# Two attention layers on eight cores: in layer 1, four tiles of e a round, denominators from running totals, and row tiles over two chunks

## The chip, the cores and the metric

The kernel runs on all 8 cores of one Trainium2 chip, in two dies of four cores. The cores do not talk to each other: each takes half of one image's pixels as its queries and all of that image's pixels as keys. The metric is the device time in microseconds (us) of the slowest core. Three runs of the kernel before took 623.13, 623.32 and 623.40 us, median 623.32 us. The execution that the profiler recorded took 623.6 us, of which 621.5 us lie between the first and the last instruction of its slowest core.

## The reference

The input x is (4, 256, 64, 64): four images, 256 channels, 4096 pixels each. Two attention blocks follow one another.

```
layer 0:  q, k = Wq x, Wk x (32 rows each), v = Wv x
          x1 = gamma0 * (v @ softmax(q^T k)^T) + x
layer 1:  f, g, h = Wf x1 + bf, Wg x1 + bg, Wh x1 + bh   (32 rows each)
          x0 = h @ softmax(f^T g)^T                      (32 x 4096)
          out = gamma1 * (Wv1 x0 + bv) + x1
```

Softmax runs over the 4096 keys of an image, for each of its 4096 queries. A core computes 2048 queries of each layer, and for layer 1 it needs g and h of all 4096 pixels, so it also carries what layer 0 gives for the other half, in folded form.

## The kernel before, in words

Everything is written out by hand for the five engines, with semaphores; the order of each engine's instructions is the order of the code. Queries are cut into blocks of 512 (`QB`), keys into 32 tiles of 128 rows. A score tile is 128 keys by 512 queries, one bank of PSUM. Its exponential e is computed with the row maximum already subtracted: the (negated) maxima are two extra rows of the queries' operand. So the maximum over all 4096 keys must be known before a block begins. It comes from *row tiles*: 128 queries by 512 keys (one chunk of 8), multiplied on TensorE (`row_tile`, L583, its matmul L606) into the two banks of `mx` and reduced to one column by VectorE (`rowmax`, L1056, instruction L1059).

Layer 0 takes up the first three quarters of the span. Its e is split into a high and a low part, which ScalarE, VectorE and GpSimd share by a table of letters, one for each tile (`SPLITS`); TensorE then multiplies both parts.

Layer 1 starts at about 484 us and has four query blocks of 16 passes each; the document counts its 64 passes w = 0 to 63. A pass covers a *pair* of key tiles. Pass w of TensorE's loop does, in this order: the score matmuls of pair w+5 (`scores1`, L711, L725); row tiles for a later block; the stages planned for this pass; and, where a *group* of pairs ends, the sums of that group (`sums1`, L729). The others' loops have the same passes:

- ScalarE exponentiates both tiles of a pair in one instruction of 1024 columns (`exps1`, L954, instruction L959), out of `st` or `acc_own`, two banks each, by turns, into a ring of 10 pairs.
- `sums1` multiplies 32 columns of h by e. A tile of h fills 32 of the 128 columns of the array, so three tiles of e go side by side (L749, rows 0 to 95 of `acc`), and beside them, in rows 96 to 127, a fourth matmul with a matrix of ones (L755) adds up the denominators. This set of four is called a *round*. The operands are 32-bit floats, which TensorE runs in two passes: a matmul in the code is two instructions in the trace. The groups hold 2 to 5 pairs; the four blocks take 13, 12, 12 and 13 rounds, 50 in all.
- The operand of the ones matmul is made ahead of it: GpSimd adds the two tiles of each pair (L541, 64 of them), and VectorE adds two such sums where a group has three pairs or more (`double`, L1140, L1145, 14 of them).
- At a block's end, ScalarE copies `acc` to `xs` (L974; in block 0, which is summed in two parts with different maxima, VectorE joins them, L1151 and L1156). TensorE turns the 32 rows of denominators (`turn_l`, L770, L775), VectorE inverts them (L1161), TensorE spreads them over the partitions (`spread_l`, L784), VectorE scales (`normalise`, L1169), TensorE multiplies by Wv1 (`widen`, L793, two matmuls), and VectorE adds x1 (`finish`, L1177). In blocks 0 to 2 this lies in the passes of the next block; in block 3 it is the end of the kernel.
- Row tiles in layer 1 use one bank of `mx` each, by turns: 84 of them in passes 0 to 40 (37, 31 and 16 in the first three stretches of 16 passes). In a pass where a group ends, up to two of them come after the group's first round.

The profile calls `st` and the two banks of `rest` by those names; `rest` holds `acc` and `aux`, the bank for everything small. The maximum of block 0 is taken twice (`AGAIN`): once over 7 chunks, and again when the last chunk has come, which is why block 0 has two parts, pairs 0 to 13 and pairs 14 and 15.

## Time and profile before

| | |
|---|---|
| median of 3 runs | 623.32 us |
| profiled execution, device time | 623.6 us |
| its span, slowest core (core 6) | 621.5 us |
| spans of the 8 cores | 617.1 to 621.5 us |
| busy share of the span: TensorE, VectorE, ScalarE, GpSimd | 95%, 72%, 76%, 67% |
| share of the chain that ended last: TensorE, VectorE, ScalarE | 75%, 9%, 8% |
| layer 1, from TensorE's pass 0 to its last round | 484.5 to 612.6 us |

The busy share counts the time in which an instruction of the engine is under way. The matmuls' ends are modelled, and each overlaps the next, so 95% is no measure of how well TensorE is used; the distance from one start to the next is. The profile gives the idle time in front of an instruction together with what ended it, and the chain of waits is followed back from the last instruction to what released each step.

### The profile page before, as it was taken

What the parts mean: (1) busy time and instruction counts of PE and PEld (TensorE: products, weight loads), DVE (VectorE), ACT (ScalarE), POOL (GpSimd) and SP (SyncE); (2) the same over time, 40 slices, a digit from 0 to 9 for tenths busy, and PEclk for the clock granted to TensorE, in tenths of its full rate; (3) what the DMA queues carried; (4) which work ended last, traced back from release to release, by engine and by line L of the source; (5) the groups of instructions that cost most, each with busy time, mean ns of one, the idle gap of its engine ahead of it and who ended that gap; (6) DMA issues with size and microseconds to landing.
All of it is one profiled execution on the core that took longest, in us unless ns stands there. A gap on an engine that the chain in (4) does not pass through costs nothing.

```text
span 621.5 us, 7861 instructions; the slowest of 8 cores (617.1 to 621.5 us)
## 1 busy us (share of the span) xinstructions
PE 589.6 (95%) x2562; PEld 394.7 (63%) x2562; DVE 447.7 (72%) x746; ACT 469.9 (76%) x1003; POOL 418.6 (67%) x346
## 2 busy tenths in 40 slices
PE   8998999999989999998999999999979899999896
PEld 3776777677757777775777777677746434444342
DVE  1887888978686788686878877378568777776422
ACT  2987889998899999788989878967658535454661
POOL 3179997982759687767788757676629618557692
PEclk9997999999999999997999999999999989999999
DMA  8910000000000000000000000000000000000001
GB/s 218 315 71 1 0 1 1 1 0 2 1 0 1 1 2 1 0 2 0 1 1 2 0 2 0 1 0 2 1 1 0 1 1 1 17 18 18 17 18 51
DMA packets 5031, 11.92 MB, mean 19 GB/s; under 512 B 800, under 2 KB 1152, under 8 KB 4480
## 3 DMA queue, kind: packets, MB, share of 16 engines
q1 hardware_dynamic: 4992, 11.44, 6.0%
q8 instruction: 20, 0.33, 0.2%
q14 instruction: 19, 0.16, 0.1%
HBM read 9.34 MB, written 2.10 MB: 18 GB/s over the span
## 4 chain that ended last, share of the span: by engine, by line
PE 75%; DVE 9%; ACT 8%; issue 4%; POOL 2%; DMA 1%; SPq 0%; POOLq 0%; ACTq 0%
PE mx L606 11%; PE acc_own L654 8%; PE st L634 8%; PE acc_own L655 7%; PE rest L749 7%; PE acc_own L656 7%; DVE negmax L1059 5%; PE rest L671 4%; PE rest L672 4%; PE st L725 2%; PE acc_own L725 2%; ACT mx L891 2%; PE st L563 2%; PE acc_own L577 2%; ACT e_t L926 2%
## 5 line engine op out<-in xcount | busy, mean ns | idle before, releaser
L532 POOL TENSOR_TENSOR p_lo<-e_t,p_hi 128x512 fp32r<-128x512 f32 x222 | 284.7, 1301 | 115.3 <-DVE p_hi L1094 77.0
L1059 DVE TENSOR_REDUCE negmax<-mx 128x1 f32<-128x512 f32 (+1 forms) x344 | 236.1, 699 | 110.0 <-PE mx L606 105.0
L891 ACT ACTIVATE mx<-mx,negmax 128x512 f32<-128x512 f32 (+1 forms) x216 | 147.8, 684 | 36.4 <-DVE negmax L1059 34.9
L926 ACT ACTIVATE e_t<-st 128x512 f32<-128x512 f32 x256 | 153.7, 603 | 24.4 <-PE st L634 23.7
L606 PE MATMUL mx<-k_stack,q_stack 96*128 96x512 f32 x336 | 136.4, 424 | 8.3 <-ACT mx L891 6.4
L541 POOL TENSOR_TENSOR s<-e 128x512 f32<-128x512 f32 x64 | 82.2, 1309 | 47.5 <-PE rest L755 45.5
L1094 DVE TENSOR_REDUCE p_hi<-e_t 128x512 fp32r<-128x512 f32 x160 | 108.2, 677 | 5.4 <-ACT e_t L926 5.4
L654 PE MATMUL acc_own<-p_hi,xt_hi 128*128 128x512 f32 x256 | 108.1, 422 | 1.1 <-DVE y L1117 1.0
L634 PE MATMUL st<-q_stack,k_stack 98*128 98x512 f32 x256 | 104.4, 410 | 4.1 <-ACT e_t L926 2.8
L655 PE MATMUL acc_own<-p_hi,xt_lo 128*128 128x512 f32 x256 | 101.8, 398 | 0.0
L656 PE MATMUL acc_own<-p_lo,xt_hi 128*128 128x512 f32 x256 | 101.4, 396 | 0.0
L606 PEld LDWEIGHTS mx<-k_stack,q_stack 96*128 96x128 f32 x336 | 63.0, 190 | 53.7 <-ACT mx L891 19.7
L634 PEld LDWEIGHTS st<-q_stack,k_stack 98*128 98x128 f32 x256 | 48.7, 190 | 22.0 <-ACT e_t L926 9.5
L931 ACT ACTIVATE p_hi<-e_t 128x512 fp32r<-128x512 f32 x95 | 60.6, 638 | 0.1
L654 PEld LDWEIGHTS acc_own<-p_hi,xt_hi 128*128 128x128 f32 x256 | 49.1, 192 | 14.6 <-POOL p_lo L532 3.6
L655 PEld LDWEIGHTS acc_own<-p_hi,xt_lo 128*128 128x128 f32 x256 | 49.4, 193 | 12.5 <-issue 2.2
L656 PEld LDWEIGHTS acc_own<-p_lo,xt_hi 128*128 128x128 f32 x256 | 48.6, 190 | 12.0
L959 ACT ACTIVATE e<-acc_own 128x1024 f32<-128x1024 f32 x32 | 32.8, 1024 | 29.9 <-PE acc_own L725 29.6
L671 PE MATMUL rest<-p_hi,u_st 128*128 128x512 f32 x127 | 54.0, 425 | 0.9 <-DVE y L1121 0.6
L749 PE MATMUL rest<-e,h_st 128*32 128x512 f32 x256 | 50.5, 611 | 0.0
L755 PE MATMUL rest<-s,ones 128*32 128x512 f32 x100 | 50.4, 612 | 0.0
L672 PE MATMUL rest<-p_lo,u_st 128*128 128x512 f32 x127 | 50.2, 395 | 0.0
(137 smaller groups left out, 652.2 us busy)
## 6 DMA issues: line engine op xcount, KB each, us to landing
xt_raw<-in_xt SPq DMA_DIRECT2D x4, 1024.0 KB, 18.1
x_own<-in_x SPq DMA_DIRECT2D x4, 512.0 KB, 10.1
x_oth<-in_x SPq DMA_DIRECT2D x4, 512.0 KB, 10.4
out<-y SPq DMA_DIRECT2D x8, 256.0 KB, 2.5
w_vn_sb<-in_w_vn SPq DMA_DIRECT2D x1, 256.0 KB, 6.3
w_v_sb<-in_w_v SPq DMA_DIRECT2D x1, 256.0 KB, 16.7
w_all_sb<-in_w_all SPq DMA_DIRECT2D x1, 224.0 KB, 2.9
w_fgh_sb<-in_w_fgh SPq DMA_DIRECT2D x1, 96.0 KB, 9.5
```

The lines of the kernel that those rows point to most:

```text
L532: eng.tensor_tensor(p_lo[:, t % RING, :], e_t[:, t % RING, :], p_hi[:, t % RING, :].bitcast(F32), ALU.subtract).then_inc(lo_ok["pool"], 1)
L541: eng.tensor_tensor(s2[:, w % SRING, :], e1[:, w % WRING, 0:QB], e1[:, w % WRING, QB:2 * QB], ALU.add)\
L606: eng.matmul(row_bank(k), qs[0:STACK, block_at * QB + s * P:block_at * QB + (s + 1) * P], keys[0:STACK, at(c)], start=True, stop=True).the ...
L634: eng.matmul(st[:, t % 2, :], ks[0:KROWS, j * P:(j + 1) * P], qs[0:KROWS, at(unit)], start=True, stop=True).then_inc(st_psum, 1)
L654: eng.matmul(acc_own[:, c, :], x_hi, hi, start=(j == 0), stop=False)
L655: eng.matmul(acc_own[:, c, :], x_lo, hi, start=False, stop=False)
L656: mm = eng.matmul(acc_own[:, c, :], x_hi, lo, start=False, stop=(j == KT - 1))
L749: mm = eng.matmul(acc[place * D:(place + 1) * D, 0, :], h_st[:, (2 * v + half) % KT, :], e1[:, v % WRING, half * QB:(half + 1) * QB], star ...
L891: eng.activation(row_bank(k), row_bank(k), ACT.Exp, bias=negmax[:, kind, s, c:c + 1], accum_out=lpart[:, kind, s, c:c + 1]).then_inc(rowsu ...
L926: eng.activation(e_t[:, t % RING, :], st[:, t % 2, :], ACT.Exp).then_inc(exp_ok, 1)
L1059: eng.tensor_reduce(negmax[:, maxima_of(unit), s, c:c + 1], row_bank(k), AX.X if unit != NOWN else AX.XY, ALU.max, negate=True)\
L1094: return eng.tensor_reduce(out, in_, AX.X, ALU.max)
```

## The change

Five things change in layer 1.

1. Every group has two pairs, and a round holds four tiles of e, in all 128 rows of `acc`; the ones matmul is gone. There are 8 rounds a block, 32 in all. `w_o`, `xs` and `x0n` grow from 96 rows to 128.
2. Denominators: for each *part* (block 0 has two parts, the others one), GpSimd keeps one running total of 512 columns and VectorE one of 1024 columns; a table (`BY_DVE`) says which pairs VectorE takes. GpSimd does 19, 0, 19, 17 and 13 adds of 512 columns in the five parts, VectorE 3, 1, 5, 6 and 8 adds of 1024 columns. At a block's end TensorE multiplies each 128 columns of the totals, as the stationary operand, by a single column of ones (`count`, L856 to L861): 12 matmuls a part, 8 in the part without GpSimd. `turn_l` is gone. The first part's count is scaled and added in by VectorE (`lower_l`, `l_both`).
3. The row tiles left for layer 1's passes are done for two chunks at once, two matmuls and one reduction over 1024 columns, by turns in `mx` and in `acc_own`: 40 of these and 4 single ones, with at most one a pass from pass 1 on, save pass 4.
4. So scores no longer have `acc_own` until pass 48: each half of a pair goes to one bank of `st`, and ScalarE exponentiates the halves one by one (512 columns). From pair 48 on it is as before. The ring of e has 11 pairs.
5. In layer 0, 40 of 256 letters of `SPLITS` differ, two layer 1 row tiles stand one step later, and one tile that went through the sums whole (letter w) is split like the others.

```diff
-WRING = 10
-SRING = 6
-SHARE = (2, 4)
-MID = 2
+WRING = 11
+SHARE = (1, 1)
+MID = 1
...
-WROWS = ((0, 9), (9, 23), (23, 41))
+WROWS = ((0, 7), (7, 23), (23, 41))
...
-    cuts = {0: [0, 3, 5, 10, SECOND, NW], NOWN - 1: [0, 3, 6, 8, 10, 14, NW]}.get(i, [0, 4, 6, 9, 12, NW])
+    cuts = {0: [0, 2, 4, 6, 8, 10, 12, SECOND, NW], NOWN - 1: [0, 2, 4, 6, 8, 10, 12, 14, NW]}.get(i, [0, 2, 4, 6, 8, 10, 12, 14, NW])
...
+BY_DVE = [[2, 5, 6, 11], [14, 15], [2, 5, 10, 7, 14, 12], [0, 1, 10, 9, 11, 13, 15], [1, 3, 5, 7, 9, 10, 13, 14, 15]]
...
-    for stage, after in (("turn_l", 0), ("spread_l", 2), ("widen0", 4), ("widen1", 9)):
+    for stage, after in (("count", 1), ("spread_l", 3), ("widen0", 5), ("widen1", 10)):
         plan("wtensor", w + after, stage, unit)
-    for stage, after in (("invert_l", 1), ("normalise", 3), ("finish0", 4), ("finish1", 9)):
+    for stage, after in (("invert_l", 1), ("normalise", 4), ("finish0", 5), ("finish1", 10)):
         plan("wdve", w + after, stage, unit)
...
+    if is_pair(k):
+        return (0, 1) if k % 2 == 0 else (4, 5)
     return (k % 2,)
...
-            for w in range(NOWN * NW):
-                eng.wait_ge(exp1_ok, w + 1)
...
-                eng.tensor_tensor(s2[:, w % SRING, :], e1[:, w % WRING, 0:QB], e1[:, w % WRING, QB:2 * QB], ALU.add)\
-                   .then_inc(s2_ok, 1)
+            for p, n, w in POOL_ADDS:
+                total = total_pool[:, p % 2, :]
+                eng.wait_ge(exp1_ok, exps_done(w))
+                if n == 0:
...
+                    eng.tensor_tensor(total, e1[:, w % WRING, 0:QB], e1[:, w % WRING, QB:2 * QB], ALU.add)\
+                       .then_inc(pool_total_ok, 1)
+                else:
+                    for half in range(2):
+                        eng.wait_ge(pool_total_ok, pool_added(w) - 2 + half)
+                        eng.tensor_tensor(total, total, e1[:, w % WRING, half * QB:(half + 1) * QB], ALU.add)\
+                           .then_inc(pool_total_ok, 1)
...
-                for n in range(0, len(tiles), 3):
-                    for place, (v, half) in enumerate(tiles[n:n + 3]):
+                for n in range(0, len(tiles), 4):
+                    for place, (v, half) in enumerate(tiles[n:n + 4]):
...
-                        mm = eng.matmul(acc[XROWS:P, 0, :], ones[:, :], total, start=(opens and n == 0),
-                                        stop=(closes and n // 3 == len(sums) - 1))
...
+            def count(part):
...
+                for signal, value, total in totals:
+                    eng.wait_ge(signal, value)
+                for s in range(SUB):
+                    for n, (signal, value, total) in enumerate(totals):
+                        mm = eng.matmul(aux[:, 0, s:s + 1], total[:, s * P:(s + 1) * P], ones[:, 0:1],
+                                        start=(n == 0), stop=(n == len(totals) - 1))
+                mm.then_inc(counted, 1)
...
             def exps1(w):
...
+                for half in range(2):
+                    eng.wait_ge(st1_psum, 2 * w + half + 1)
+                    eng.activation(e1[:, w % WRING, half * QB:(half + 1) * QB], st[:, half, :], ACT.Exp)\
+                       .then_inc(exp1_ok, 1)
...
-            def double(w):
...
+            def add_pair(p, n, w):
+                before = BY_DVE[p][0]
+                eng.wait_ge(exp1_ok, exps_done(w))
...
+                total = total_dve[:, p % 2, :]
+                eng.tensor_tensor(total, e1[:, before % WRING, :] if n == 1 else total, e1[:, w % WRING, :], ALU.add)\
+                   .then_inc(dve_total_ok, 1)
```

In VectorE's loop `add_pair` stands where `double` stood: behind the pass's row maxima, ahead of a `maximum` planned for the pass. VectorE adds in passes 5, 6, 11 (part 0), 15 (part 1), 21, 23, 26, 28, 30 (block 1), 33, 41, 42, 43, 45, 47 (block 2) and 51, 53, 55, 57, 58, 61, 62, 63 (block 3).

Two places show how instructions move. The first is TensorE where block 1 ends and block 2 begins (passes 31 to 33). `L725` and `L812` are scores, `L606` and `L685` row tiles, `L749` and `L833` tiles of e times h, `L755` the ones matmul. Before, with the last rounds of the group that ends in pass 31 and then the turning of `xs`:

```order
L749 MATMUL rest<-e,h_st 32x512 x3
L755 MATMUL rest<-s,ones 32x512
L606 MATMUL mx<-k_stack,q_stack 128x512 x2
L749 MATMUL rest<-e,h_st 32x512 x3
L755 MATMUL rest<-s,ones 32x512
L749 MATMUL rest<-e,h_st 32x512 x2
L755 MATMUL rest<-s,ones 32x512
L725 MATMUL acc_own<-q_stack,k_stack 128x512 x2
L606 MATMUL mx<-k_stack,q_stack 128x512 x2
L775 MATMUL rest<-ident,xs 128x32 x4
```

And in the change, from the scores of pass 31 on:

```order
L812 MATMUL st<-q_stack,k_stack 128x512 x2
L833 MATMUL rest<-e,h_st 32x512 x4
L812 MATMUL st<-q_stack,k_stack 128x512 x2
L685 MATMUL mx<-k_stack,q_stack 128x512 x2
L812 MATMUL st<-q_stack,k_stack 128x512 x2
L685 MATMUL acc_own<-k_stack,q_stack 128x512 x2
L860 MATMUL rest<-ones,total_dve 128x1 x2
L860 MATMUL rest<-ones,total_pool 128x1
L860 MATMUL rest<-ones,total_dve 128x1 x2
L860 MATMUL rest<-ones,total_pool 128x1
...
L833 MATMUL rest<-e,h_st 32x512 x4
```

The four transposes of `xs` are replaced by twelve single-column matmuls on the totals, and a group's sums are one round of four tiles.

The second place is VectorE in passes 4 to 9, around the second maximum of block 0 (`again_parts`) and the first of block 1 (`nm_parts`). Before:

```order
L1059 TENSOR_REDUCE negmax<-mx 128x1 x11
L1070 TENSOR_REDUCE again_parts<-negmax 128x4
L1094 TENSOR_REDUCE nm_cols<-again_parts 128x4
L1075 TENSOR_REDUCE again_parts<-nm_cols 128x4
L1077 TENSOR_REDUCE nm_cols<-again_parts 128x4
L1079 TENSOR_TENSOR lower<-again_parts,nm_parts 128x4
L1059 TENSOR_REDUCE negmax<-mx 128x1 x5
L1070 TENSOR_REDUCE nm_parts<-negmax 128x4
```

And in the change, where reductions out of `acc_own` are those over two chunks, as are those out of `mx` other than the four in a row:

```order
L1163 TENSOR_REDUCE negmax<-acc_own 128x1
L1163 TENSOR_REDUCE negmax<-mx 128x1 x4
L1174 TENSOR_REDUCE again_parts<-negmax 128x4
...
L1183 TENSOR_TENSOR lower<-again_parts,nm_parts 128x4
L1163 TENSOR_REDUCE negmax<-mx 128x1
L1252 TENSOR_TENSOR total_dve<-e 128x1024
L1163 TENSOR_REDUCE negmax<-acc_own 128x1
L1252 TENSOR_TENSOR total_dve<-total_dve,e 128x1024
L1174 TENSOR_REDUCE nm_parts<-negmax 128x4
```

The five single reductions between the two maxima have become two wide ones, and two adds of 1024 columns now stand ahead of block 1's maximum.

## Rows read from the trace of the kernel before

**Rows 1.** The page: busy time, share of the span, instructions, by engine.

```profile
PE 589.6 (95%) x2562; PEld 394.7 (63%) x2562; DVE 447.7 (72%) x746; ACT 469.9 (76%) x1003; POOL 418.6 (67%) x346
```

**Rows 2.** Busy time by stretch: the four blocks of layer 1 (stretch, length, engines, clock).

```profile
484.50:526.70 42.20, 38.31 (x181) 16.60 (x179) 30.67 (x53) 20.05 (x24) 21.32 (x18) 0.96 0.00 1
526.70:559.90 33.20, 32.66 (x170) 14.70 (x168) 25.82 (x45) 16.48 (x17) 17.91 (x15) 1.00 0.04 17
559.90:590.90 31.00, 28.73 (x156) 12.04 (x153) 17.31 (x28) 17.07 (x18) 20.98 (x16) 1.00 0.05 17
590.90:612.60 21.70, 21.56 (x127) 8.05 (x124) 5.80 (x7) 11.34 (x12) 18.43 (x14) 1.00 0.07 25
```

**Rows 3.** Chain of waits in pass 19 and after (start us, us, what).

```profile
531.28 0.47 PE st L725 x2
531.75 0.47 PE mx L606 x2
532.22 0.56 PE rest L749 x3
...
533.21 0.66 PE mx L606 x2
...
534.44 0.42 PE rest L749 x3
...
534.87 0.42 PE rest L749 x2
...
536.62 0.86 PE rest L793 x2
```

**Rows 4.** Weight loads on TensorE: timeline (start us, us); last, their group (mean ns).

```profile
16.15 1.99 PEld L577 LDWEIGHTS acc_own<-w_u,x_own 128*128 128x128 f32 x16
...
490.39 0.32 PEld L708 LDWEIGHTS rest<-ident,h_rows 32*128 32x128 f32 x4 [1.77 <-issue]
...
L708 PEld LDWEIGHTS rest<-ident,h_rows 32*128 32x128 f32 x28 | 2.2, 136 | 4.0 <-issue 4.0
```

**Rows 5.** Durations in ns (min/median/max) of VectorE's and GpSimd's instructions, by line.

```profile
L1059 DVE TENSOR_REDUCE negmax<-rest x24: 681/681/1225, 17.1 to 85.7; 128x1 f32<-128x512 f32 x16, 128x1 f32<-128x1024 f32 x8
L1145 DVE TENSOR_TENSOR s<-s x14: 681/688/1757, 491.0 to 607.1; 128x512 f32<-128x512 f32 x14
L541 POOL TENSOR_TENSOR s<-e x64: 1255/1283/1736, 481.0 to 609.4; 128x512 f32<-128x512 f32 x64
```

**Rows 6.** VectorE and GpSimd meeting, from the timeline of each.

```profile
586.32 1.75 DVE L1145 TENSOR_TENSOR s<-s 128x512 f32<-128x512 f32 x1 [4.57 <-POOL s L541]
...
587.48 1.74 POOL L541 TENSOR_TENSOR s<-e 128x512 f32<-128x512 f32 x1
```

**Rows 7.** VectorE in passes 4 and 5, from its timeline.

```profile
494.41 4.54 DVE L1059 TENSOR_REDUCE negmax<-mx 128x1 f32<-128x512 f32 x7 [0.84 <-PE mx L606]
...
502.68 1.23 DVE L1079 TENSOR_TENSOR lower<-again_parts,nm_parts 128x4 f32<-128x4 f32 x1
```

**Rows 8.** ScalarE's exponentials, from the page's groups (busy us, mean ns, idle before).

```profile
L926 ACT ACTIVATE e_t<-st 128x512 f32<-128x512 f32 x256 | 153.7, 603 | 24.4 <-PE st L634 23.7
...
L959 ACT ACTIVATE e<-acc_own 128x1024 f32<-128x1024 f32 x32 | 32.8, 1024 | 29.9 <-PE acc_own L725 29.6
```

**Rows 9.** The end of the kernel, from the timeline of all engines.

```profile
612.68 0.60 ACT L974 ACTIVATE xs<-rest 128x512 f32<-128x512 f32 x1 [3.41 <-PE rest L755]
...
613.86 0.18 DVE L1161 RECIPROCAL l_inv<-rest 128x4 f32<-128x4 f32 x1 [6.03 <-PE rest L775]
...
617.72 0.75 DVE L1177 SCALAR_TENSOR_TENSOR y<-mx,gbo,x_own 128x512 f32<-128x512 f32 x1
```

**Rows 10.** Span and granted TensorE clock of two cores, and one stretch of core 6.

```profile
core 0: 617.8 us, clock 0.994
...
core 6: 621.5 us, clock 0.986
...
495.00:500.00 5.00, 4.35 (x15) 1.25 (x15) 3.95 (x7) 1.30 (x3) 2.40 (x2) 0.84 0.00 0
```

More of the change, by code:

```diff
@@ L94, with exps_done, pool_added, dve_added @@
 FIRST_SUMMED = ENDS[SECOND - 1] + 1
-DOUBLED = [group[2 * d - 2 * (len(group) // 3)] for group in WGROUPS for d in range(len(group) // 3)]
+PARTS = [(0, SECOND), (SECOND, NW)] + [(i * NW, (i + 1) * NW) for i in range(1, NOWN)]
+PARTS_OF = [[0, 1]] + [[i + 1] for i in range(1, NOWN)]
+BY_DVE = [[2, 5, 6, 11], [14, 15], [2, 5, 10, 7, 14, 12], [0, 1, 10, 9, 11, 13, 15], [1, 3, 5, 7, 9, 10, 13, 14, 15]]
+BY_DVE = [sorted(PARTS[p][0] // NW * NW + v for v in pairs) for p, pairs in enumerate(BY_DVE)]
+assert all(len(set(pairs)) == len(pairs) and pairs[-1] < PARTS[p][1] and pairs[0] >= PARTS[p][0] for p, pairs in enumerate(BY_DVE))
+DVE_ADDS = [(p, n, w) for p, pairs in enumerate(BY_DVE) for n, w in enumerate(pairs) if n]
+POOL_ADDS = [(p, n, w) for p, (a, b) in enumerate(PARTS)
+             for n, w in enumerate([w for w in range(a, b) if w not in BY_DVE[p]])]
+assert all(len(pairs) >= 2 for pairs in BY_DVE)
+WIDE_FROM = 3 * NW
+def exps_done(w):
+    return 2 * min(w + 1, WIDE_FROM) + max(w + 1 - WIDE_FROM, 0)
+def pool_added(w):
+    return sum(1 if n == 0 else 2 for p, n, v in POOL_ADDS if v <= w)
+def dve_added(w):
+    p = [w in pairs for pairs in BY_DVE].index(True)
+    last = max(w, BY_DVE[p][1])
+    return sum(v <= last for q, n, v in DVE_ADDS)
 def kind_of(unit):
@@ L211, with in_pairs @@
 early = [row for at in ROWS_AT for row in at]
-left = {unit: [row for row in by_chunk(unit, ARRIVAL) if row not in early] for unit in range(LAYER1 + 1, LAYER1 + NOWN)}
+def in_pairs(unit):
+    chunks = [c for c in ARRIVAL if (unit, 0, c) not in early]
+    return [(unit, s, pair) for pair in zip(chunks[::2], chunks[1::2]) for s in range(SUB)]
 for i, (start, end) in enumerate(WROWS):
-    plan_maximum(LAYER1 + 1 + i, spread(left[LAYER1 + 1 + i], row_slots(start, end), WROWS_AT), "w")
+    plan_maximum(LAYER1 + 1 + i, spread(in_pairs(LAYER1 + 1 + i), row_slots(start, end), WROWS_AT), "w")
 for engine, w, stage in (("wdve", 0, "take_sums"), ("wtensor", 0, "fold1"), ("wact", 0, "g_hi"),
@@ L240, with is_pair, column_of @@
 assert all((unit < LAYER1) == (k < ROWS0) for k, (unit, s, c) in enumerate(ROWS))
+COLUMNS = {}
+for unit, s, c in ROWS:
+    COLUMNS.setdefault((unit, s), []).append(c)
+def is_pair(k):
+    return ROWS[k][0] == NOWN or isinstance(ROWS[k][2], tuple)
+def column_of(k):
+    unit, s, c = ROWS[k]
+    return c if unit < LAYER1 else COLUMNS[unit, s].index(c)
 def banks_of(k):
@@ L262 @@
 BEFORE, LAST_ON_ACC, LAST_ON_AUX = rows_before()
+LAST_ON_OWN = max([k for k in range(len(ROWS)) if 4 in banks_of(k)], default=0)
+assert all(not at for at in WROWS_AT[WIDE_FROM + 1 - AHEAD:])
 def last_row(unit):
     if unit == LAYER1:
-        return max(k for k, row in enumerate(ROWS) if row[0] == unit and row[2] < NBLK - 1)
+        return max(k for k, row in enumerate(ROWS) if row[0] == unit and row[2] != NBLK - 1)
     if unit == AGAIN:
@@ L361, in build, with wide_bank @@
         acc, aux = rest[:, 0:1, :], rest[:, 1:2, :]
-        wide = [st, acc_own]
+        def wide_bank(w):
+            return acc_own if w >= WIDE_FROM and (w - WIDE_FROM) % 2 else st
         banks = [mx[:, 0, :], mx[:, 1, :], acc[:, 0, :], aux[:, 0, :]]
@@ L366, in row_bank @@
             first = banks_of(k)[0]
-            return banks[first] if len(banks_of(k)) == 1 else mx[:, :, :] if first == 0 else rest[:, :, :]
+            if len(banks_of(k)) == 1:
+                return banks[first]
+            return {0: mx, 2: rest, 4: acc_own}[first][:, :, :]
         def values_bank(unit, c):
@@ L862, in _ @@
             last = LAYER1 + NOWN - 1
-            turn_l(last)
+            count_block(last)
             spread_l(last)
@@ L1159, in invert_l @@
                 i = unit - LAYER1
[L1160 to L1162 removed]
+                eng.wait_ge(counted, PARTS_OF[i][-1] + 1)
+                l = aux[:, 0, 0:SUB]
+                if i == 0:
+                    eng.wait_ge(l_first_ok, 1)
+                    eng.tensor_tensor(l_both[:, :], l, l_first[:, :], ALU.add).then_inc(l_both_ok, 1)
+                    eng.wait_ge(l_both_ok, 1)
+                    l = l_both[:, :]
+                eng.reciprocal(l_inv[:, :], l).then_inc(l_inv_ok, 1)
             def normalise(unit):
@@ L1231, in _ @@
                     k += 1
-                if w - 1 in DOUBLED:
-                    double(w - 1)
+                for p, n, v in DVE_ADDS:
+                    if v == w:
+                        add_pair(p, n, v)
                 for _ in range(len(WROWS_AT[w]) - early_rows(w)):
```

136 lines of the change are left out of this document (75 added, 61 removed).

## The prediction

> **What bounds the kernel now.** The page's first table comes first: TensorE is busy 95% of the span, the others 67 to 76% [rows 1]; the reader should take from it only where to look. Next the busy times by stretch, cut at the four blocks of layer 1 [rows 2]. I call them A to D: 42.2, 33.2, 31.0 and 21.7 us. TensorE is busy 32.7 of 33.2 us in B and 21.6 of 21.7 in D, but 38.3 of 42.2 in A, where its clock is also down (0.96). VectorE is at 31 of 42 us in A and 26 of 33 in B, and nearly free in D. So B and D are TensorE's, A is shared, C is in between. Last the chain, for TensorE's true pace [rows 3]: a pair of score or row matmuls is 0.47 us, one pass of a round 0.42 to 0.43, thus 0.855 a round; a round between other matmuls takes 0.56 + 0.42 and the pair behind it 0.66 instead of 0.47, which is 0.33 us for going in and out. A `widen` is 0.86.
>
> With these paces I add up TensorE's work in each block before. A: 16 score pairs 7.5, 37 row tiles 8.7, 13 rounds 11.1, 10 entries 3.3, small things 3.9: 34.5 us. B, C and D come to 31.5, 27.3 and 20.6. Against the walls, 7.7, 1.7, 3.7 and 1.1 us are left as waits.
>
> **The change on TensorE.** 50 rounds become 32: 18 x 0.855 = 15.4 us less. Entries: 33 before (20 groups that stand apart, 13 interrupted for row tiles), 30 after, 1.0 less. Row matmuls stay but for two. Against that stands `count`: 12 matmuls in two passes each, so 24 weight loads of 128 columns with almost nothing to stream. Nothing like it is in the trace. From above: the 64-column matmuls of layer 0, 16 loads in 1.99 us [rows 4], 0.124 each, or 0.12 when the last one's length is not counted whole. From below: the transposes of h_rows, whose loads last 136 ns each but come 4 in 0.32 us [rows 4], so (0.32 - 0.136) / 3 = 0.061. I take 0.12: same data type and weight shape, the same double pass. Then a count is 2.86 us, and 1.9 for the part with 8 matmuls; five of them 13.3, against 4 x 0.4 = 1.6 for the transposes that go. At 0.061 they would be 6.8.
>
> The Trainium skill says in "TensorEngine Tiling (Array Packing)", Instruction Overhead, that a matmul with one column has the latency of one with about 60; rows 4 bear that out only as far as 64 columns go. By "TensorE: Matmul & The Clock Gate", LDWEIGHTS, a load of 128 columns takes 107 ns, and an estimate by that page is 2.6 us a count, 0.3 less than the row gives.
>
> After, TensorE's work is A 32.7, B 28.6, C 26.3, D 19.1: 7.2 us less in sum, if every wait stays. Behind the last round, `xs` no longer has to be copied and turned ahead of the inversion, 612.68 to 613.86 us, 1.2 us [rows 9], but the last count stands there with 2.86 + 0.15: 1.8 more. By TensorE alone: -5.4 us.
>
> **The change on VectorE.** 80 reductions of 512 columns at 0.69 become 40 of 1024 at 1.225 [rows 5]: 55.2 to 49.0 us. The 14 doublings (0.69 each at the median, some far longer) go, and 23 adds of 1024 columns come. Before has none that wide: the add of 512 takes 0.681 alone, and a reduction grows by 0.54 from 512 to 1024, so 1.22 alone. They are not alone. Where an add of VectorE starts while GpSimd adds, it took up to 1.757 us instead of 0.681 [rows 5], and GpSimd's next one then took 1.74 instead of 1.28 [rows 6]: each waits until the other is done, and GpSimd loses 0.45 us to an add of 0.68, so about 0.98 to one of 1.22. VectorE's wait lies between 0 (GpSimd idle) and 1.07 us (it has just begun); GpSimd's adds alone fill some 80% of a block, and its busy rest when VectorE comes is half an add on average, 0.64, of which 0.13 overlap [rows 6]: I take 0.45. So 1.67 an add, 38 us, bounds 28 and 53.
>
> The Trainium skill's "SBUF — State Buffer", Who interferes with whom, states this as an exclusive lock: a VectorE instruction with two SBUF inputs and a GpSimd instruction that reads SBUF block each other for a whole instruction. Rows 6 agree that the second waits, but GpSimd lost 0.45 us, not the full 0.68; by the rule as it stands GpSimd would lose 1.22 an add, 5.5 us more over all.
>
> VectorE's busy time by block, from rows 2 with 37, 31, 16 and 0 reductions and the doublings out and the new ones in: A 30.7 to 33.6, B 25.8 to 28.4, C 17.3 to 22.1, D 5.8 to 15.7 us. GpSimd: an add 1.28 [rows 5] and 0.08 for the wait on its own total, which no row shows (0 to 0.2), 1.36; 19, 19, 17, 13 of them and 0.98 for each add of VectorE is A 29.8, B 30.7, C 29.0, D 25.5. In B to D that is 85 us against TensorE's 74, but it begins a block's pairs as soon as they are exponentiated, five passes (some 9 us) ahead. ScalarE's halves at 0.60 each [rows 8] are 1.2 us a pair instead of 1.02, against 1.2 to 2 us a pass: hidden.
>
> **The three together.** With these durations I walked through the 64 passes, each engine in its own order, noting where TensorE waits.
>
> - A. In pass 4 TensorE waits today for seven reductions in a row [rows 7], with one bank each; now three wide ones and four single stand there with twice the banks and no round in the way, and pass 5 begins 4 us earlier. But the adds of passes 5 and 6 stand ahead of block 1's maximum, behind `lower` (1.23, rows 7), and TensorE needs it in pass 8: 3 us are given back. Counting and shorter rounds: A ends at 524.0 instead of 526.7, -2.7.
> - B. VectorE has five adds among 15 wide reductions and keeps TensorE back in passes 21 (`normalise` behind a reduction) and 29 to 31: 31.8 us instead of 33.2, -1.4.
> - C. One stall of 0.9 us in front of the count of pass 33, whose last add (pass 30) stands behind two reductions; none of the waits of today's passes 42 to 46. 29.0 instead of 31.0, -2.0.
> - D. TensorE ends its rounds in 19.8 instead of 21.7, -1.9. Then it waits: `finish` of pass 58 leaves VectorE about 601.9, and three adds of 1.67 follow, to 607.0, GpSimd ends at 606.0; the rounds were done at 604.6. +2.4. The count after it, +1.8.
>
> Sum -3.8. Half a microsecond more for the clock in that end (below), 0.4 less for the tile that is no longer whole (two passes as in a `widen`, 0.86, become a pair of 0.47, rows 3); for the other letters of the table in layer 0 I take nothing, with 1.5 us to either side. The profiled execution took 623.6 us, 0.3 above the median; -3.7 on the median of 623.32 is 619.6 us.
>
> **Rivals.**
>
> 1. *Counts cost little and nothing waits behind VectorE.* At 0.061 a load the five counts are 6.5 us cheaper; about 5 of them on the path. For it: the trace's short transposes; against: those are not double passes. 614.6 us.
> 2. *Slower: VectorE's adds meet GpSimd every time.* Each add in A, B and D stands ahead of a maximum, a reduction that TensorE waits for, or the end. At the full wait of 1.07 us each costs 0.62 more than I took; 17 of them on the path, 10.5 us, a third of it hidden as in C: 623.32 - 3.7 + 7 = 626.6 us. For it: the longest of the 14 doublings took 1.757 us [rows 5] with GpSimd busy 18 to 21 us a block [rows 2], and it will be busy for most of it; against: where the two alternate, each finds the other near its end, and the median doubling was not held up at all. It decides from 1.89 us an add on (1.67 + 3.7 / 17).
> 3. *Slower too: the clock.* Core 0 is done after 617.8 us at a mean clock of 0.994, core 6 after 621.5 at 0.986 [rows 10]. In A core 6's clock falls (0.84 over 495 to 500 us, rows 10) just after TensorE waited for VectorE in pass 4; 0.96 over 42.2 us [rows 2] is 1.7 us lost. Counts stream next to nothing for 3 us. If all five bring such a fall and A's own goes, that is 4 x 1.7 = 6.8 us: 626.4. For it: the fall in A came where TensorE had little to do; against: C before has 3.7 us of waits at a clock of 1.00 [rows 2].
> 4. *No net change.* The gain in TensorE's rounds is given back by B's and D's waits alone, as in C today: 623 us.
>
> **Chances.** The forecast (617.5 to 622) 0.45; rival 1 and more gain 0.18; rival 4 0.16; rival 2 0.13; rival 3 0.08. What this kernel's measurement can tell from no change is about 0.2%, 1.25 us; so the borders are 622.1 and 624.6 us. Faster: 0.45 + 0.18 and a little of rival 4, 0.65. Same 0.14. Slower 0.21. The range reaches from rival 1 to the near side of rivals 2 and 3, a little wider for layer 0: 613.5 to 626 us; the forecast's own is 617.5 to 622.
>
> **What would show it.** Right: 32 rounds at 0.855; a count near 2.9 us; adds of VectorE between 1.2 and 2.3 us with a mean near 1.7; blocks of about 39.5, 32, 29 and 20 us; a gap between the last round and the last count, ended by VectorE's add. Wrong: a count under 2 us (rival 1), a mean add over 1.9 us with waits of TensorE for reductions in B (rival 2), or a lower clock behind the counts (rival 3). If layer 0 gets shorter or longer by more than 1.5 us, the table of letters was mis-sized.

## The result and the profile after

The changed kernel takes 640.58 us (median of 4 runs, 638.92 to 641.19), the kernel before 623.36 us beside it: a ratio of 1.027, 95% interval 1.0251 to 1.0289. It is 2.7% slower, 21 us above the forecast and outside its range. The profiled execution took 641.19 us, its slowest core (core 5) spans 639.4 us. In one or two executions of experiments 2, 4, 9 and 12 the cores of one die ran slower at a lower clock; times and ratios below leave these out.

The page of the changed kernel: busy time by engine, which answers to [rows 1], and the granted clock of TensorE in 40 slices of 16 us.

```profile
PE 602.8 (94%) x2558; PEld 411.0 (64%) x2558; DVE 469.1 (73%) x719; ACT 473.3 (74%) x1051; POOL 431.5 (67%) x350
...
PEclk9996999999999999999999999999999795998886
```

By the first line nothing has happened: shares as before, TensorE with as many instructions. The second has the news, in its last nine digits: in layer 1 the clock is under 0.9 in six slices. The blocks, in the windows' columns of [rows 2] (the last stretch is the end, from the last round on):

```profile
487.20:529.20 42.00, 38.94 (x179) 19.42 (x178) 32.77 (x39) 21.25 (x40) 23.13 (x18) 0.91 0.00 1
529.20:567.00 37.80, 37.00 (x159) 19.60 (x155) 26.85 (x29) 17.96 (x33) 26.78 (x22) 0.82 0.04 15
567.00:600.40 33.40, 31.86 (x152) 15.05 (x148) 25.41 (x24) 17.48 (x29) 24.46 (x18) 0.90 0.04 16
600.40:622.90 22.50, 22.30 (x122) 10.21 (x118) 13.09 (x12) 11.77 (x14) 17.91 (x11) 0.85 0.07 24
622.90:639.40 16.50, 8.41 (x32) 5.41 (x32) 5.13 (x6) 0.46 (x1) 0.39 (x1) 0.65 0.08 32
```

The clock was 0.96, 1.00, 1.00 and 1.00 in A to D [rows 2]; it is 0.91, 0.82, 0.90 and 0.85 now, and 0.65 in the end. A is as long as before, B 4.6 us longer, C 2.4, D 0.8, though 18 of 50 rounds are gone. Where the clock falls shows in finer windows around the two counts of block 0, and in TensorE's timeline of the same stretch:

```profile
525.30:528.80 3.50, 3.50 (x32) 2.91 (x32) 2.37 (x3) 0.00 (x0) 0.51 (x1) 1.00 0.00 0
528.80:535.60 6.80, 6.80 (x26) 5.46 (x22) 3.14 (x3) 2.17 (x4) 6.21 (x6) 0.50 0.00 0
535.60:542.50 6.90, 6.90 (x24) 4.00 (x23) 2.21 (x4) 2.17 (x4) 5.37 (x5) 0.50 0.00 0
542.50:549.00 6.50, 5.89 (x28) 2.11 (x28) 4.78 (x6) 2.17 (x4) 4.42 (x4) 1.00 0.00 0
```

```profile
525.30 0.61 PE L860 MATMUL rest<-ones,total_dve 128*128 128x1 f32 x4 [0.39 <-DVE y L1262]
...
528.07 1.25 PE L833 MATMUL rest<-e,h_st 128*32 128x512 f32 x8
529.25 1.22 PE L812 MATMUL st<-q_stack,k_stack 98*128 98x512 f32 x2
...
532.84 3.41 PE L860 MATMUL rest<-ones,total_dve 128*128 128x1 f32 x16
```

The first count runs from 525.30 to 528.14 us at the upper level, 2.4 GHz, with no gap in the engine from its first matmul on (0.39 us of waiting stand ahead of it). From 528.80 us, 0.7 us behind it, the clock is at 1.2 GHz, for 13.7 us: a score pair takes 1.22 us, and block 0's second count 3.41 us for 16 matmuls. On this core the clock falls behind the counts of passes 33 and 49 too.

The terms of the sum that did not depend on the clock came out near their size. VectorE's adds, by line (min/median/max in ns), and GpSimd's from the page's groups:

```profile
L1252 DVE TENSOR_TENSOR total_dve<-total_dve,e x18: 1215/1702/2337, 509.1 to 624.5; 128x1024 f32<-128x1024 f32 x18
L1252 DVE TENSOR_TENSOR total_dve<-e x5: 1214/1368/2143, 505.2 to 604.6; 128x1024 f32<-128x1024 f32 x5
...
L623 POOL TENSOR_TENSOR total_pool<-total_pool,e 128x512 f32<-128x512 f32 x64 | 90.0, 1406 | 28.5 <-ACT e L1061 18.6
```

And the end, from TensorE's timeline, to lay beside [rows 9]:

```profile
619.91 2.78 PE L833 MATMUL rest<-e,h_st 128*32 128x512 f32 x24
625.96 0.58 PE L860 MATMUL rest<-ones,total_dve 128*128 128x1 f32 x4 [3.26 <-DVE total_dve L1252]
...
628.11 0.99 PE L860 MATMUL rest<-ones,total_dve 128*128 128x1 f32 x4
...
631.92 2.05 PE L887 MATMUL rest<-x0n,w_o_sb 128*128 128x512 f32 x2 [0.93 <-DVE x0n L1286]
```

Three rounds in 2.78 us, then 3.3 us of waiting for VectorE's last add, then the last count, whose matmuls become slower while it runs, and a `widen` pair at half speed.

### The profile page after: what moved, and what is told of

It is laid out like the page before. It is cut to its first block, busy times and chain, and to the rows that moved or that the text cites. A ratio compares the mean times of both kernels' runs of the same rounds, so it can differ in the third digit from the quotient of the medians.

```text
span 639.4 us, 7879 instructions; the slowest of 8 cores (627.6 to 639.4 us)
## 1 busy us (share of the span) xinstructions
PE 602.8 (94%) x2558; PEld 411.0 (64%) x2558; DVE 469.1 (73%) x719; ACT 473.3 (74%) x1051; POOL 431.5 (67%) x350
## 4 chain that ended last, share of the span: by engine, by line
PE 73%; ACT 9%; DVE 8%; issue 5%; POOL 2%; DMA 2%; SPq 0%; ACTq 0%; POOLq 0%; DVEq 0%
PE mx L691 8%; PE acc_own L739 7%; PE st L719 7%; PE acc_own L740 7%; PE acc_own L741 7%; PE st L812 6%; PE rest L833 5%; PE rest L756 4%; DVE negmax L1163 4%; PE rest L757 3%; ACT mx L985 3%; ACT e_t L1020 2%; PE rest L860 2%; PE st L645 2%; PE mx L685 2%
## 5 line engine op out<-in xcount | busy, mean ns | idle before, releaser
L1163 DVE TENSOR_REDUCE negmax<-mx 128x1 f32<-128x512 f32 (+1 forms) x284 | 208.1, 739 | 93.6 <-PE mx L691 77.6
L985 ACT ACTIVATE mx<-mx,negmax 128x512 f32<-128x512 f32 (+1 forms) x216 | 147.7, 684 | 37.8 <-DVE negmax L1163 36.3
L691 PE MATMUL mx<-k_stack,q_stack 96*128 96x512 f32 x256 | 105.0, 419 | 7.3 <-ACT mx L985 5.5
L719 PE MATMUL st<-q_stack,k_stack 98*128 98x512 f32 x256 | 105.1, 412 | 6.8 <-ACT e_t L1020 5.8
L623 POOL TENSOR_TENSOR total_pool<-total_pool,e 128x512 f32<-128x512 f32 x64 | 90.0, 1406 | 28.5 <-ACT e L1061 18.6
L1061 ACT ACTIVATE e<-st 128x512 f32<-128x512 f32 x96 | 52.1, 594 | 50.8 <-PE st L812 48.5
L691 PEld LDWEIGHTS mx<-k_stack,q_stack 96*128 96x128 f32 x256 | 48.2, 188 | 33.7 <-ACT mx L985 17.1
L719 PEld LDWEIGHTS st<-q_stack,k_stack 98*128 98x128 f32 x256 | 48.7, 191 | 25.6 <-ACT e_t L1020 13.2
L740 PEld LDWEIGHTS acc_own<-p_hi,xt_lo 128*128 128x128 f32 x256 | 49.2, 192 | 12.5 <-issue 2.2
L812 PE MATMUL st<-q_stack,k_stack 98*128 98x512 f32 x112 | 47.9, 495 | 1.7 <-ACT e L1061 1.1
L812 PEld LDWEIGHTS st<-q_stack,k_stack 98*128 98x128 f32 x112 | 21.3, 209 | 37.1 <-ACT e L1061 22.7
```

Of the source, the lines that this page charges most:

```text
L623: eng.tensor_tensor(total, total, e1[:, w % WRING, half * QB:(half + 1) * QB], ALU.add)\
L691: eng.matmul(row_bank(k), qs[0:STACK, block_at * QB + s * P:block_at * QB + (s + 1) * P], keys[0:STACK, at(c)], start=True, stop=True).the ...
L719: eng.matmul(st[:, t % 2, :], ks[0:KROWS, j * P:(j + 1) * P], qs[0:KROWS, at(unit)], start=True, stop=True).then_inc(st_psum, 1)
L740: eng.matmul(acc_own[:, c, :], x_lo, hi, start=False, stop=False)
L812: mm = eng.matmul(wide_bank(w)[:, half, :], ks1[0:KROWS, j * P:(j + 1) * P], qs[0:KROWS, at(i)], start=True, stop=True)
L985: eng.activation(row_bank(k), row_bank(k), ACT.Exp, bias=negmax[:, kind, s, c:c + 1], accum_out=lpart[:, kind, s, c:c + 1]).then_inc(rowsu ...
```

## The experiments

Theory C: the single-column counts bring the clock down, and the lower clock is the loss. Rival S (theory W in the expectations): the new order (waits for ScalarE, VectorE, GpSimd, layer 0) is the loss, and the clock falls because TensorE has less to do. All times are medians; each experiment ran beside runs of the kernel before on the same chip, and a ratio is against those, with its 95% interval. Those medians lie between 622.6 and 623.6 us, so a difference between two experiments can be off by about 1 us.

**1. Counts of 128 columns.** The same weights, in the same number, stream 128 columns of ones instead of one.

```diff
-        ones = sb("ones", [P, D])
+        ones = sb("ones", [P, P])
...
-                        mm = eng.matmul(aux[:, 0, s:s + 1], total[:, s * P:(s + 1) * P], ones[:, 0:1],
+                        mm = eng.matmul(aux[:, 0, s * P:(s + 1) * P], total[:, s * P:(s + 1) * P], ones[:, :],
```

> The changed kernel with one thing different: count multiplies the totals by 128 columns of ones instead of 1 (the result is read from the first of each 128). Theory C (the clock): a stretch of single-column matmuls lets TensorE's clock fall, five times in layer 1, and all else went about as forecast. Then a count takes as long as before (pitch 0.11 to 0.13 us, the weight load sets it), the clock stays at the upper level behind the counts of passes 15, 17, 33 and 49, and the time falls from 640.6 to 620 to 625 us. Theory W (waits): the clock falls because TensorE stands still for the adds of VectorE and GpSimd, and the counts are innocent. Then the falls stay and the time is 636 to 643 us.

630.1 us, ratio 1.0116 (1.0094 to 1.0138): 10.5 us less for more work, or 9.6 us by the ratios. That is 6 us below rival S's range and 5 us above the one expected of theory C. The blocks and the end of core 5, in windows:

```profile
487.47:529.38 41.91, 38.85 (x180) 19.39 (x179) 32.80 (x39) 21.22 (x40) 22.98 (x18) 0.92 0.00 1
529.38:562.23 32.85, 31.90 (x159) 15.41 (x155) 27.25 (x30) 17.97 (x33) 29.35 (x22) 1.00 0.05 17
562.23:593.19 30.96, 29.36 (x153) 13.62 (x149) 24.49 (x23) 17.53 (x29) 24.61 (x17) 1.00 0.05 17
593.19:612.30 19.11, 19.11 (x122) 9.06 (x118) 13.69 (x11) 11.61 (x13) 18.00 (x11) 1.00 0.08 29
612.30:628.20 15.90, 7.03 (x36) 5.13 (x32) 6.10 (x6) 0.60 (x1) 2.60 (x2) 0.89 0.09 33
```

B, C and D are at a clock of 1.00 again; 4.9, 2.4 and 3.4 us of the changed kernel's B, C and D are gone. A count at the upper level takes as long as before: the matmuls start 0.112 us apart, against 0.113. Theory C holds for about 10 us; some 7 us above the kernel before remain.

**2 and 3. The same stretch in the kernel before.** Five times 12 matmuls on data that nobody reads, with one column and with 128, where the denominators are turned and the decay is spread.

```diff
+            def stretch():
+                for _ in range(12):
+                    eng.matmul(aux[:, 0, 2 * P:2 * P + 1], w_v_sb[:, 0, 0:P], ones[:, 0:1], start=True, stop=True)
```

> The kernel before, with 12 single-column matmuls on constant weights added at the five places where the change has its counts (ahead of the decay's transposes in pass 14, and of the four turnings of the sums); their results are not used. Theory C: 5 x 2.7 us of added work and a fall of the clock behind most of them, 1.7 to 6 us each in a stretch that TensorE sets: 623.4 + 13.5 + 7 to 20 = 644 to 657 us, mean clock of the slowest core under 0.97. Theory W: only the added work, 634 to 638 us, clock 0.985 as before.

> The same stretches in the kernel before, but with 128 columns to stream each. Theory C: the same added work, 5 x 2.7 to 3.2 us, and no fall: 636 to 640 us, clock about 0.985. Theory W: 634 to 640 us too, and no difference to the run with single columns.

One column: 649.42 us, ratio 1.0425 (1.0404 to 1.0445). 128 columns: 636.96 us, ratio 1.0227 (1.0207 to 1.0247). Both are in the ranges that theory C gave. The work alone costs some 14 us, single columns 12.5 us on top, 2.5 us a stretch. Windows of the slowest core, first with one column, then with 128:

```profile
520.00:560.00 40.00, 39.91 (x196) 22.79 (x194) 22.73 (x41) 14.32 (x16) 18.35 (x15) 0.83 0.02 8
560.00:600.00 40.00, 37.93 (x204) 17.73 (x200) 22.78 (x40) 18.91 (x21) 22.41 (x19) 0.96 0.06 20
600.00:634.00 34.00, 32.53 (x190) 14.81 (x191) 7.91 (x8) 14.84 (x17) 20.31 (x16) 0.94 0.04 16
```

```profile
520.00:560.00 40.00, 39.39 (x223) 21.30 (x217) 26.72 (x46) 16.98 (x18) 21.12 (x17) 1.00 0.04 14
560.00:600.00 40.00, 37.58 (x216) 17.55 (x215) 20.47 (x33) 20.71 (x23) 24.07 (x20) 1.00 0.04 14
600.00:634.00 34.00, 28.87 (x176) 13.71 (x174) 8.59 (x11) 10.31 (x11) 15.90 (x13) 1.00 0.09 31
```

Here the order of the other engines is the kernel before's, so rival S can't explain the 0.83. TensorE is 39.91 of 40 us busy at that clock: it is not lack of instructions either. It holds for all cores: with one column the clock is 0.50 to 0.77 in the 7 us behind each of the 40 stretches (five on each of eight cores), with 128 it is 0.99 or 1.00 behind 39 of them.

**4. Layer 0 as before**, in the changed kernel.

```diff
-Q_STACKS = ((22, 25, 28), (70, 73, 76), (134, 137, 140))
+Q_STACKS = ((22, 25, 28), (70, 73, 76), (134, 136, 140))
...
-            a, b = (12, 27) if own else (7, 23)
+            a, b = (11, 27) if own else (7, 23)
```

> The changed kernel with layer 0's table of letters, two of its row slots, one copy step and one stage's pass as they were before; layer 1 as changed. If the new table costs layer 0 about 3 us (layer 1 began at 487.2 instead of 484.2 us on core 5), the time falls to 637 to 639 us, and the fall of the clock at about 459 us goes. If that fall was only brought by the slowest core's luck, the time stays at 640 to 641 us.

639.30 us, ratio 1.0257 (1.0226 to 1.0288): 1.3 us less, within the intervals of both. Part 5 of the change is at most a small part of the loss. It does bring one fall of the clock of its own: over 440 to 482 us, the end of layer 0, four cores of the changed kernel (1, 3, 5 and 6) have 0.96, and all eight of this run and of the kernel before 1.00. On core 5 it comes where TensorE has waited 2.10 us for VectorE's `x_own`.

**5 and 6. Row tiles where no group ends.** With 128 columns, what is left? By line, the score matmuls of experiment 1 (core 5) with their weight loads, and what ended the idle time in front of them (us, times):

```profile
  ACT e L1061: 25.0, 51
  issue: 11.9, 16
  ACT e L1057: 6.1, 9
```

In the kernel before, the exponentials ended 6.8 us of such idle time, in 11 times. Most of the 25.0 us is not lost: 23.8 of them are idle time of the weight loads, under which earlier matmuls run, and only 1.1 us are TensorE's own. What is lost hides in the busy time, as two passes of block B show:

```profile
534.82 0.74 PE L812 MATMUL st<-q_stack,k_stack 98*128 98x512 f32 x2
535.39 0.63 PE L685 MATMUL acc_own<-k_stack,q_stack 96*128 96x512 f32 x2
536.09 0.99 PE L812 MATMUL st<-q_stack,k_stack 98*128 98x512 f32 x2
536.91 0.63 PE L685 MATMUL mx<-k_stack,q_stack 96*128 96x512 f32 x2
```

A pass without a round takes 1.27 us, and the two banks of `st` can't come back so fast (score, two halves of 0.6 us, one behind the other); so the next row tile starts 0.82 us behind its scores instead of 0.57. Eight such passes a block make some 2 us, an estimate from these rows. The pass with the round then takes 2.38. So:

```diff
-SHARE = (1, 1)
+SHARE = (2, 0)
```

> The changed kernel with two edits: the counts multiply by 128 columns of ones instead of one (630.1 us by itself), and layer 1's wide row tiles stand two in each pass in which no group of rounds ends and none in the others (before this edit one in each). Theory: with 128 columns what is left against the kernel before is mostly a wait of TensorE for ScalarE. A pass without rounds takes 1.27 us, so the two score banks come round too fast (PE st waits for e 23.8 us in 47 times, against 3.7 before), while the passes with rounds are 2.38 us long and leave ScalarE idle. With the row tiles in the short passes both are near 1.8 us: 3 to 5 us less in blocks B and C, 625 to 627 us. Rival: the blocks are as long as VectorE's and GpSimd's adds make them, and the wait for the scores only moves: 629 to 632 us.

> The run before it (128 columns of ones, row tiles in the passes without rounds), and layer 0's numbers (the table of letters, the stacks of queries, the start of the row tiles) as they were in the kernel before. Theory: layer 0 of the change is 1.1 us longer in the median (639.5 against 640.6 when this alone is undone), so 1 to 2 us less than the run beside it. Rival: the clock falls in layer 0 on some cores whatever the table, so no difference over 0.5 us.

634.86 us, ratio 1.0169 (1.0133 to 1.0205), and 630.60, 1.0114 (1.0091 to 1.0137), with layer 0 as before on top. Run 5 is slower than experiment 1 and than its rival's range, run 6 is level with experiment 1: nothing is gained, as the rival had it. On core 0 an undisturbed couple of passes fell from 1.27 + 2.38 to 1.51 + 1.68 us, as the theory has it, but TensorE now waits elsewhere. TensorE's waits in block C of core 0:

```profile
PE rest L887 <- DVE x0n L1286: 2.1, 1, 2.1
PE rest L887 <- ACT q_stack L1003: 1.2, 1, 1.2
PE rest L860 <- DVE total_dve L1252: 0.8, 1, 0.8
```

TensorE comes to the first `widen` earlier than `normalise` has its x0n. What the 4.3 us between runs 5 and 6 are, more than either expectation, is not clear: the fall in layer 0's end (0.96 on five cores of run 5, none of run 6) is a part, but three cores of run 5 have a low clock in B and C that the other five lack.

**9. VectorE's adds made narrow**, in experiment 1: 18 of the 23 take 8 columns, so the denominators lack the rest of those sums.

```diff
-                eng.tensor_tensor(total, e1[:, before % WRING, :] if n == 1 else total, e1[:, w % WRING, :], ALU.add)\
-                   .then_inc(dve_total_ok, 1)
+                if n == 1:
+                    eng.scalar_tensor_tensor(total, e1[:, before % WRING, :], ones[:, 0:1], e1[:, w % WRING, :],
+                                             ALU.add, ALU.add).then_inc(dve_total_ok, 1)
+                else:
+                    eng.tensor_tensor(total[:, 0:8], total[:, 0:8], e1[:, w % WRING, 0:8], ALU.add)\
+                       .then_inc(dve_total_ok, 1)
```

> The changed kernel with 128 columns of ones in the counts (630.1 us by itself), and 18 of VectorE's 23 adds take 8 columns instead of 1024 (the sum over those pairs is left out of the denominators; the first add of each part stays whole and adds a constant, so that nothing becomes zero). Theory: the adds cost what they hold up. At the end TensorE waits 4 us for three of them: that wait goes but for GpSimd's last add, 3 to 4 us less. In blocks A to C they stand ahead of reductions and of the x0n for which TensorE waits: another 2 to 4 us. So 622 to 625. Rival: A to C are held by ScalarE's exponentials and the score banks alone, the adds cost only the end: 626 to 627.

623.43 us, ratio 1.0013 (0.9993 to 1.0032): 6.7 us less than experiment 1. By stretch, core 3:

```profile
486.02:528.04 42.02, 38.88 (x179) 19.39 (x178) 31.04 (x39) 21.21 (x40) 22.43 (x18) 0.92 0.00 1
528.04:560.90 32.86, 31.90 (x158) 15.41 (x155) 24.91 (x30) 17.97 (x33) 26.94 (x22) 1.00 0.04 17
560.90:591.86 30.96, 29.36 (x153) 13.62 (x149) 15.39 (x22) 17.52 (x29) 22.83 (x18) 1.00 0.05 17
```

A, B and C are as long to 0.1 us. So the adds cost nothing there, against the theory of that run, whose number came out all the same; the end is 5.3 us shorter (10.6 us instead of 15.9), as neither the wait (3.9 us) nor the falling clock in the last count (4.2 us instead of 2.9) is left. The other 1.4 us are layer 1's earlier start on this core. GpSimd's adds took 1.31 instead of 1.47 us: 68 x 0.16 / 18, each add of VectorE costs GpSimd 0.6 us.

**10. Row tiles and exponentials as before**, with 128 columns: parts 3 and 4 of the change undone.

```diff
-SHARE = (1, 1)
+SHARE = (2, 2)
...
-WROWS = ((0, 7), (7, 23), (23, 41))
+WROWS = ((0, 8), (8, 24), (24, 41))
...
-WIDE_FROM = 3 * NW
+WIDE_FROM = 0
...
-    return [(unit, s, pair) for pair in zip(chunks[::2], chunks[1::2]) for s in range(SUB)]
+    return [row for row in by_chunk(unit, ARRIVAL) if row not in early]
```

> The changed kernel with 128 columns of ones in the counts (630.1 us by itself), and the row tiles and exponentials of layer 1 as in the kernel before: row tiles over one chunk, two in a pass, each with its own reduction, and the scores of pair after pair in two double banks with one exponential of 1024 columns each. Theory: the waits of TensorE for single score banks (0.5 us in each pass without rounds) go, but VectorE gets its 40 reductions back as 80, 6 us more work, in blocks in which it is already 26 of 33 us busy: blocks B and C together 2 us shorter to 2 us longer, 628 to 632 us. Rival: the halved exponentials are the reason why B and C gained nothing, and VectorE has room: both blocks 2 us shorter each, 625 to 627.

636.81 us, ratio 1.0215 (1.0197 to 1.0232), 6.7 us slower than experiment 1 and beyond both expectations. TensorE's waits in layer 1, fastest core (us, times, longest):

```profile
PE mx L689 <- DVE negmax L1161: 4.0, 7, 1.3
PE rest L858 <- DVE total_dve L1250: 3.9, 1, 3.9
```

With 80 reductions VectorE is late for the row tiles, and B takes 37.9 us there instead of 32.9, at a clock of 0.96. Parts 3 and 4 together are worth their price; the wait of the halves is the smaller evil.

**7 and 8. The end.** Run 7 is run 6, with the last pair's e multiplied by the ones on TensorE; run 8 puts the ones in as weights in blocks 1 to 3, so that no spreading is needed, and inverts 512 columns.

```diff
+BY_PE = [NOWN * NW - 1]
...
+                    terms = [(exp1_ok, 0, e1[:, w, half * QB:(half + 1) * QB]) for half in range(2)] + totals[::-1]
```

> The run with 128 columns, balanced row tiles and the old layer 0, and the last pair of the last block is added by neither VectorE nor GpSimd: TensorE multiplies the two halves of its e by the ones itself, ahead of the totals, which come in the order of GpSimd's, then VectorE's. Theory: at the end TensorE waits 4 us for VectorE's last adds at a falling clock and the count then takes 4.2 us instead of 2.8; with one add of 2.1 us less on VectorE and 1.8 us of TensorE's own counting in the gap it takes 2 to 4 us off. Rival: GpSimd ends only 1.4 us earlier than VectorE and takes the add's place as the last, so under 1 us.

```diff
+                        mm = eng.matmul(aux[:, 0, :], ones[:, :], total, start=(n == 0 and part < NOWN),
+                                        stop=(n == len(totals) - 1))
...
+                    eng.reciprocal(l_wide[:, :], aux[:, 0, :]).then_inc(l_inv_ok, 1)
```

> The run before it, and in blocks 1 to 3 the counts take a matrix of 128 x 128 ones as weights and stream the totals, 512 columns in two passes each, so that the denominators stand in every partition: no transposes behind the reciprocal, which VectorE then takes of 128x512 instead of 128x4. Theory: three totals at 0.86 are 2.6 us, as a count of single columns, but the chain behind the last count loses the spreading (0.37 + 0.75 us): 1 us less than the run beside it if the wide reciprocal costs about as much as another 512-column operation of VectorE (0.68). Rival: a reciprocal is slower by column than other operations (only the 128x4 one, 0.18 us, is in the traces); at four times 0.68 the tail and each block are 2 us longer, and the run is 2 to 6 us slower than the one beside it.

628.39 us, ratio 1.0083 (1.0057 to 1.0109), 2.2 us less than run 6, at the near edge of what was expected. And 633.79, 1.0170 (1.0141 to 1.0198), 5.4 more than run 7, as the rival had it, for this line of VectorE's (busy us, mean ns); TensorE's waits for x0n grew with it, from 5.2 us (run 7, core 6) to 11.1 (run 8, core 5):

```profile
L1287 DVE RECIPROCAL l_wide<-rest 128x512 f32<-128x512 f32 x3 | 10.1, 3353 | 5.7 <-PE rest L866 5.7
```

A reciprocal of 512 columns is five times a reduction of them.

**11 and 12. The small steps moved.** Run 11 is run 7 with block 0's late row tiles in pass 5, the steps at a block's end one pass later where TensorE waited for them, and the last row tiles earlier. Run 12 gives TensorE two pairs of the last block and VectorE one of GpSimd's.

```diff
-spread(by_chunk(LAYER1, ARRIVAL[-1:]), [4, 4], WROWS_AT)
+spread(by_chunk(LAYER1, ARRIVAL[-1:]), [5, 5], WROWS_AT)
...
-    for stage, after in (("count", 1), ("spread_l", 3), ("widen0", 5), ("widen1", 10)):
+    late = int(w == NW)
+    for stage, after in (("count", 1 + late), ("spread_l", 3 + late), ("widen0", 6 + late), ("widen1", 10)):
```

> The run in which TensorE counts the last pair itself (128 columns, balanced row tiles, old layer 0; 628.4 us), with the places of layer 1's small steps moved: the four late row tiles of block 0 a pass later, block 0's first count, count, spreading and normalising a pass later, each first widening a pass later, and the row tiles of the last block end two passes earlier. Theory: those are the steps at which TensorE waits in that run (1.7 us for block 0's lowered sums, 2.1 us for x0n in B and in C, 1.2 us for the maximum of the last block): 3 to 6 us less, 622 to 625. Rival: VectorE is late by a fixed amount of work and the waits move on to the next step: 627 to 629.

```diff
-BY_PE = [NOWN * NW - 1]
+BY_PE = [NOWN * NW - 2, NOWN * NW - 1]
```

> The run with the moved steps (623.45 us, as long as the kernel before), and in the last block TensorE counts the last two pairs of e itself instead of one, and VectorE takes one pair of GpSimd's. In that run TensorE waited 3.6 us for GpSimd's last add (606.3 us), VectorE was done at 603.9, and the count then ran at a falling clock: 5.5 us for what takes 2.8. Theory: TensorE's own counting fills the gap to 604.6, GpSimd is done two adds earlier at 603.6, VectorE as before; no wait, no fall, the count ends at 607.4 instead of 611.9: 3 to 4.5 us less, 619 to 620.5, faster than the kernel before. Rival: VectorE's later start on its own pairs (its adds meet GpSimd's) takes the wait's place: 621.5 to 623.

Run 11: 623.45 us, ratio 0.9993 (0.9981 to 1.0005), 4.9 less than run 7 and level with the kernel before. Run 12: 619.46 us, ratio 0.9929 (0.9901 to 0.9957), 0.7% faster than the kernel before. Both are in the ranges that their theories gave. TensorE's timeline at the end of run 12, core 5:

```profile
601.03 2.78 PE L835 MATMUL rest<-e,h_st 128*32 128x512 f32 x24
603.74 3.84 PE L865 MATMUL rest<-ones,e 128*128 128x128 f32 x32
607.42 1.06 PE L865 MATMUL rest<-ones,total_pool 128*128 128x128 f32 x8
608.31 1.95 PE L865 MATMUL rest<-ones,total_dve 128*128 128x128 f32 x16
610.62 0.62 PE L892 MATMUL rest<-ident,l_inv 128*128 128x128 f32 x4 [0.36 <-DVE l_inv L1292]
```

No wait between the last round and the last count, and no lower clock: from the first e to the end of the count it takes 6.5 us at a clock of 1.00, with one pair more, where run 11 needed 11 at 0.72.

## Why the prediction was wrong

**The clock: the step that failed most.** The sum had half a microsecond for it, at the end alone, and rival 3, which named the counts as the cause, had a chance of 0.08 and a price of 6.8 us. It was what happened, and dearer: about 10 us (experiment 1), and 2.5 us a stretch in the kernel before, where the price taken was 1.7. That price came from one fall in A [rows 10]; behind the two counts of block 0 the clock stayed down for 13.7 us. The counter-argument misled: the 3.7 us that the sum left over for C, at a clock of 1.00 [rows 2], were not one gap (TensorE's longest wait there is 0.7 us), and the counts are no waits at all. "Busy", as a row shows it, was taken for work that keeps the clock up: 39.91 of 40 us were busy at 0.83, 39.39 at 1.00 (runs 2 and 3). The Trainium skill, in "TensorE: Matmul & The Clock Gate", Part 1, calls the lower level the default, which activity lifts; the fall behind TensorE's wait of 2.10 us in layer 0's end agrees (experiment 4), and runs 2 and 3, with equal numbers of matmuls at either clock, do not contradict it.

**The counts' own time: right at the upper level.** 0.113 us a weight load (0.12 taken), 2.84 us a count (2.86); where the clock was down, 16 took 3.41 us. Rival 1, with 0.061, was wrong.

**VectorE's and GpSimd's adds: right in size.** 1.21 us alone (1.22), 1.68 in the mean (1.67), up to 2.34; GpSimd's 1.31 where most of VectorE's are gone (1.36). What each of VectorE's adds takes from GpSimd was put too high, 0.98 against 0.6. Rival 2 fell: the mean stayed below 1.89, and without most of the adds A to C are no shorter (experiment 9).

**"ScalarE's halves: hidden": wrong.** Their busy time is hidden, their latency is not: two single banks hold the scores back by some 2 us a block (the estimate of experiment 5). That, and steps that stood behind others on VectorE, is why the walk through the passes was too hopeful where the clock was not to blame. Forecast, changed kernel, experiment 1 (core 5 of both; us):

| | forecast | changed | 128 columns |
|---|---|---|---|
| A | 39.5 | 42.0 | 41.9 |
| B | 31.8 | 37.7 | 32.9 |
| C | 29.0 | 33.4 | 31.0 |
| D, to the end of its rounds | 19.8 | 22.3 | 19.2 |
| wait for VectorE's last add | 2.4 | 3.3 | 3.9 |
| last count | 2.9 | 3.6 | 4.2 |

In A, "pass 5 begins 4 us earlier" was nearly so (14.6 us from pass 0 instead of 17.9), but the clock fell behind those passes as it had before, and for longer: at 0.92 (experiment 1) 8% of 41.9 us, 3.4 us by that estimate, are lost, against 1.7 before [rows 2]. B and C of experiment 1 are 1.1 and 2.0 us above the walk. Experiments 5, 10 and 11 speak against any one wait as the reason: take the exponentials' away and x0n is late, take the wide reductions away and the row tiles are. Only with several steps moved did A, B and C take 37.8, 33.5 and 29.1 us (run 12, core 5), B no shorter than in the kernel before.

**The end: right in kind, too small.** 3.3 to 3.9 us instead of 2.4, and behind the wait the clock fell in the last count, 1.3 us more; without the wait (experiment 9, run 12) it did not.

**Layer 0 at nothing, with 1.5 us to either side: too little, by how much is not settled.** Layer 1 starts 0.2 to 3.1 us later by core; undoing it gave 1.3 us in one pairing, 4.3 in another. Every profiled run with the new table has two to five cores at a clock of 0.96 over 440 to 482 us, none with the old table has one: 0.04 x 42 us, 1.7 us on such a core, by that estimate.

Of the 21 us that the forecast was off, about 10 are the clock behind the counts. In experiment 1, A to C account for 5.5, the end for 2.8, with D 0.6 to the good; the rest, about 3, was not taken apart: layer 0 and the spread between cores are in it.

## What to carry to other kernels

Single-column matmuls are not free where many stand in a row: the clock falls behind them, and 128 columns kept the same pace (0.112 us each), so stream as many columns as cost nothing. Putting other matmuls in between was not tried. Read the granted clock by stretch before the busy shares, which did not show a loss of 2.7%. Work that is taken off a bounding engine comes back as waits in the steps planned for the old pace; move those steps before judging the change: here that made 628.4 into 623.5 us, and TensorE's counting of a second pair 619.5.
